# Sums of down weights in attention, moved from VectorE to GpSimd on the odd cores

### What does this kernel compute?

```python
# x: (4, 4096, 2048) f32; attention of 16 heads of 128; FFN with 5632 inner columns and ternary weights
def attn(x, Wq, Wk, Wv, Wo):
    q, k, v = ((x @ W).reshape(B, T, H, Dh) for W in (Wq, Wk, Wv))
    scores = jnp.einsum('bthd,bshd->bhts', q, k) * jnp.tril(ones)     # masked scores are 0, not -inf
    a = jax.nn.softmax(scores / T ** 0.5, axis=-1)
    return jnp.einsum('bhts,bshd->bthd', a, v).reshape(B, T, H * Dh) @ Wo

def ffn(x, gate_w, up_w, down_w, gate_s, up_s, down_s):
    g = (x @ gate_w.T) * gate_s
    u = (x @ up_w.T) * up_s
    return ((silu(g) * u) @ down_w.T) * down_s

x = x + layernorm(attn(layernorm(x), Wq, Wk, Wv, Wo))
x = x + layernorm(ffn(layernorm(x), gate_w, up_w, down_w, gate_s, up_s, down_s))
```

### What does the change do?

On an odd core the four sums of each unit are issued by GpSimd instead of VectorE, at the same steps of GpSimd's own program, behind its select for two steps ahead, its load of projection weights and its cast of that step. Even cores keep them on VectorE. The name `first`, which was 0, goes away with no effect.

```diff
-        self.first = 0
-        npc = 8 + 44 + 22 - self.late - self.first
-        self.cast_at = {ok[len(ok) * n // npc]: self.first + n for n in range(npc)}
+        npc = 8 + 44 + 22 - self.late
+        self.cast_at = {ok[len(ok) * n // npc]: n for n in range(npc)}
@@ VectorE
-        if g in K.uop:
+        if not odd and g in K.uop:
             unit_forms(*K.uop[g])
         if g < K.ng:
             add_group(g)
@@ GpSimd
+    def unit_forms(u, x):
+        buf = c.unit[odd][u // 2 % 2 if odd else u % 2]
+        B0, B1, B2, B3 = (buf[:, 1024 * k:1024 * k + 1024] for k in range(4))
+        if x == 0:
+            E.wait_ge(S[f"ul{u % 2}"], 16 * (u // 2 + 1))
+            E.tensor_tensor(B0, B1, B0, op=ALU.subtract).then_inc(S["um"], 1)
+        elif x == 1:
+            E.tensor_tensor(B1, B3, B1, op=ALU.subtract).then_inc(S["um"], 1)
+        elif x == 2:
+            E.wait_ge(S["um"], 4 * u + 1)
+            E.tensor_tensor(B3, B3, B0, op=ALU.subtract).then_inc(S["um"], 1)
+        else:
+            E.wait_ge(S["um"], 4 * u + 3)
+            E.tensor_tensor(B2, B2, B3, op=ALU.subtract).then_inc(S["um"], 1)
@@ GpSimd, loop over the steps, behind select(g + 2), w_load
         if g in K.cast_at:
             cast(K.cast_at[g])
+        if odd and g in K.uop:
+            unit_forms(*K.uop[g])
```

More of the change, by code:

```diff
@@ L1663, in pool_program @@
         w_load(n)
-    for n in range(K.first):
-        cast(n)
     select(0)
```

### What did one profiled run look like?

The page is one execution under the profiler, slowest core; times in us unless marked ns, Lnnn a source line. Parts: engine busy times, 40 slices in busy tenths (PEclk is TensorE's granted clock), DMA queues, the critical chain, the costliest instruction groups (busy, mean ns, idle before and its releaser), DMA issues.

```text
span 3497.5 us, 53451 instructions; the slowest of 8 cores (3366.9 to 3497.5 us)
## 1 busy us (share of the span) xinstructions
PE 3386.2 (97%) x17692; PEld 1681.6 (48%) x17692; DVE 2043.0 (58%) x2701; ACT 1322.6 (38%) x1734; POOL 358.0 (10%) x673
## 2 busy tenths in 40 slices
PE   6999999989889999999999999999999999999997
PEld 3444444545445555555544455666444444444443
DVE  3332006778768888887786676666446444433436
ACT  3333116757667777777773321111000222111001
POOL 1100001111111111111111121111000000000002
PEclk9999999999999999999999999999999999999998
DMA  8433514778677676677754569666687776554557
GB/s 209 143 123 106 116 40 64 126 128 143 132 125 152 138 149 142 138 144 92 89 157 150 194 223 283 235 223 250 205 276 236 221 227 204 151 153 149 154 155 269
DMA packets 237698, 578.23 MB, mean 165 GB/s; under 512 B 109744, under 2 KB 126128, under 8 KB 211120
## 3 DMA queue, kind: packets, MB, share of 16 engines
q1 hardware_dynamic: 194016, 402.74, 37.2%
q0 software_dynamic: 21840, 148.91, 23.4%
q10 hardware_dynamic: 21568, 23.08, 1.9%
HBM read 544.26 MB, written 210.76 MB: 216 GB/s over the span
## 4 chain that ended last, share of the span: by engine, by line
PE 89%; DMA 4%; DVE 3%; issue 2%; ACT 1%; POOL 1%; DVEq 0%; POOLq 0%; ACTq 0%; SPq 0%
PE ps L769 26%; PE ps L601 16%; PE ps L822 13%; PE ps L551 12%; PE ps L639 7%; PE ps L619 7%; PE ps L714 6%; DMA sdw<-vh 1%; DVE acc L926 1%; DMA vh<-dwc 1%; DMA wv<-wv 1%; PE ps L516 1%; DMA vh<-vscr 1%; POOL P L1656 1%; ACT P L1407 0%
## 5 line engine op out<-in xcount | busy, mean ns | idle before, releaser
L1407 ACT ACTIVATE P<-ps 128x1024 bf16<-128x1024 f32 (+2 forms) x752 | 738.1, 984 | 390.1 <-PE ps L619 291.2
L926 DVE TENSOR_TENSOR acc<-acc,P 128x1024 f32<-128x1024 f32 (+4 forms) x752 | 743.9, 989 | 80.7 <-ACT P L1407 10.6
L601 PE MATMUL ps<-xT_o,wr_o 128*128 128x512 bf16 (+1 forms) x3072 | 751.4, 371 | 2.3 <-ACT kh L1398 0.4
L769 PE MATMUL ps<-z,gw 128*128 128x512 bf16 x2464 | 532.0, 379 | 0.0
L619 PE MATMUL ps<-qh_o,kh 128*128 128x512 bf16 (+1 forms) x1760 | 435.3, 341 | 25.6 <-ACT P L1407 25.0
L551 PE MATMUL ps<-wv,xT_o 128*128 128x512 bf16 x2048 | 450.5, 381 | 7.9 <-DMA wv<-wv 7.9
L601 PEld LDWEIGHTS ps<-xT_o,wr_o 128*128 128x128 bf16 x3072 | 298.3, 98 | 312.9 <-issue 13.9
L639 PE MATMUL ps<-P,vh 128*128 128x512 bf16 (+1 forms) x1760 | 434.7, 341 | 8.2 <-POOL P L1656 7.8
L769 PEld LDWEIGHTS ps<-z,gw 128*128 128x128 bf16 x2464 | 241.1, 98 | 290.7
L551 PEld LDWEIGHTS ps<-wv,xT_o 128*128 128x128 bf16 x2048 | 199.6, 98 | 244.9 <-issue 12.2
L1656 POOL TENSOR_SCALAR_AFFINE_SELECT P<-P 128x128 bf16<-128x128 bf16 x224 | 155.6, 720 | 1096.6 <-ACT P L1407 1096.6
(11 more groups left out here) (132 smaller groups left out, 2536.6 us busy)
## 6 DMA issues: line engine op xcount, KB each, us to landing
guc<-gu POOLq DMA_DIRECT2D x44, 1024.0 KB, 12.2
gr<-guc SPq DMA_DIRECT2D x44, 1024.0 KB, 8.1
gw<-sgu SPq DMA_DIRECT2D x88, 512.0 KB, 4.6
dw<-sdw SPq DMA_DIRECT2D x80, 512.0 KB, 5.0
sgu<-gs POOLq DMA_DIRECT2D x66, 512.0 KB, 5.4
gw<-guc SPq DMA_DIRECT2D x66, 512.0 KB, 5.3
xs<-x SPq DMA_DIRECT2D x30, 1024.0 KB, 5.5
dw<-dwc SPq DMA_DIRECT2D x60, 512.0 KB, 5.0
```

Of the source, the lines that this page charges most:

```text
L601: t = E.matmul(c.ps[:, b:b + w], c.wr[odd][n % 3][:, i * 128:(i + 1) * 128], xT[:, i, src:src + w], start=i == 0, stop=i == 15)
L769: t = E.matmul(c.ps[:, bk:bk + w].rearrange("p (t c) -> p t c", c=128), wt[:, gu * 1024 + k * 128:gu * 1024 + (k + 1) * 128], zf[:, k], st ...
L926: E.tensor_tensor(c.acc[:, dst:dst + w], c.acc[:, dst:dst + w], P[:, src:src + w], op=ALU.add).then_inc(S["zs"], 1)
L1407: E.activation(c.P[g % 6][:, 0:nc], c.ps[:, b:b + nc], AF.Exp, scale=1.0 / 64.0).then_inc(S["edone"], 1)
```

### What were the times without the change?

| | |
|---|---|
| Time, median of 3 | 3510.34 us (3500.25 to 3671.22) |
| Profiled execution, time | 3499.38 us |
| Its span, slowest core (core 7) | 3497.5 us |
| Spans of the odd cores 1, 3, 5, 7 | 3496.1, 3490.4, 3482.8, 3497.5 us |
| Spans of the even cores 0, 2, 4, 6 | 3382.5, 3371.6, 3367.0, 3366.9 us |
| Busy on core 7: TensorE, VectorE, ScalarE, GpSimd | 97%, 58%, 38%, 10% |
| VectorE busy, 1300 to 1500 us (in attention) | 165.61 of 200 us |
| VectorE busy, 700 to 900 us | 144.86 of 200 us |

### Faster or slower?

Change in run time: +2.7%.

| | before | after |
|---|---|---|
| Median of the runs beside each other | 3505.3 us | 3600.5 us |
| Ratio (95% interval) | | 1.0267 (1.0238 to 1.0296) |
| Spans of the odd cores 1, 3, 5, 7 | 3496.1, 3490.4, 3482.8, 3497.5 us | 3583.8, 3595.3, 3583.6, 3584.1 us |
| Spans of the even cores | 3366.9 to 3382.5 us | 3340.6 to 3348.4 us |

One of the four executions of each kernel (3671.2 and 3990.3 us) was longer at a lower granted clock; all ratios here, those of the experiments too, leave such executions out.

A forecast was written before the change was run, and what follows sets the result against it. The prediction took TensorE to bound the odd cores in attention, not VectorE. From 3505 us it took 20 for the load wait and added 14 for TensorE's lag and late selects: about 3499 us, range 3465 to 3550 us.

The forecast's parts named there:

- The place of the wait for the load: Odd cores in attention: the wait for a unit's load moves from VectorE to GpSimd, saving 10 to 20 us.
- The length of a sum: GpSimd's sum of 1024 columns estimated from its 128-column select at up to 2.3 us, 200 us in all.
- Whether a sum holds VectorE: If a GpSimd sum also holds a VectorE add back, four sums cost VectorE about 9 us within some 14 us.
- what a lag of VectorE costs TensorE: VectorE's 4 us lag stays near the 5 us cushion: TensorE loses 0 to 1 us per unit, about 10 us.
- The place in GpSimd's program: On GpSimd the wait for the load does little harm, as its next select is many steps away; no separate size.
- The rival: Units start beside a fold, where VectorE lacks slack: TensorE loses 4 us each, 90 us, about 3580 us; slower by over 2%: 0.08.
- The selects: GpSimd's selects in attention come late behind the longer sums, costing a few us.

### Why was the prediction wrong?

It said 3499 us, 3465 to 3550, as a gain of 20 us and a loss of 14 us; the kernel took 3600.5 us, 2.67% more than before (interval 2.38% to 2.96%). The main cause of the slowdown: while GpSimd makes a sum, VectorE's adds to the row sums stand still, and now and then its other work, for 170 us in attention, and in the second unit of each head this comes just ahead of a fold of the row sums for which TensorE waits. On core 3 TensorE's waits for folds rose from 3.5 to 63.0 us.

Of the words used: a unit is a block of down weights of 128x4096 for which four sums are made, two units a head and 22 in all. A P buffer, one of six, holds exponentials until VectorE has added them to the row sums and TensorE has multiplied them with v. In a fold VectorE closes the row sums of a block and hands them to TensorE.

- **The place of the wait for the load.** The prediction gave 20 us for taking the wait for a unit's load off VectorE, and nothing for the 60 us of sums. This was right. With the sums on GpSimd made of one column each, the waits kept, the kernel was 0.54% faster than before, 19 us; with the same done on VectorE it took the same time as before (ratio 0.9992) and TensorE kept a wait of 11.1 us.
- **The length of a sum.** Forecast up to 2.3 us, from a select of an eighth of the columns; it took 2.13 us (median of the first sum of a unit), and 201 us in all against 200, with the times in which VectorE held it back. Right. By the Trainium skill, GPSIMD Engine Reference, section 3.1, a sum of two tensors costs about 2.6 cycles an element at 1.2 GHz. That makes 2.2 us as an estimate; the trace agrees.
- **Whether a sum holds VectorE.** Seen as possible, and priced at about 9 us a unit: four sums of 2.3 us, all of it. It was 170 us for 22 units, 7.7 us each. That VectorE is held was right, and the size nearly. With GpSimd occupied by memsets of 157 us in place of the sums, the adds kept their 1226 ns, against 1369 ns beside the sums. So GpSimd's being busy is not what holds an add of two SBUF tiles; the plain difference is that a sum reads SBUF and a memset only writes it. By the Trainium skill, SBUF — State Buffer, section "Who interferes with whom", a VectorE instruction with two inputs in SBUF contends with GpSimd instructions that read SBUF and not with those that only write, and a cast in a two-port mode contends with GpSimd too. By that rule the adds would be free beside memsets and the fold's cast would not. The traces agree with both: the cast's mean rose from 427 to 1646 ns beside memsets, and ran up to 5.0 us. (That this cast is in such a mode is inferred: it takes 0.43 us, the subtraction of the same size behind it 0.69 us.)
- **The step that failed: what a lag of VectorE costs TensorE.** The prediction set the lag of 4 us, which it expected of VectorE in a unit, against a cushion of about 5 us and took 0 to 1 us of TensorE a unit. That cushion was read from a stall in which VectorE had stood 15.94 us and TensorE 10.81 us. But the stall began just as a fold was done, so it showed the slack of the P buffers alone. VectorE's work has a second user with less slack: the fold of a block's row sums, whose result TensorE takes in its own order a few steps later. Sums moved on GpSimd from ahead of this fold to behind it, with the adds stretched just as long (1361 ns), cost 48 us less: 1.29% over the kernel before instead of 2.67%. With the sums alone as the difference (2.67% above against 0.54% below the kernel before), they cost 3.2%, 112 us, 5.1 us a unit, where 14 us for all had been forecast. The first units, whose fold leaves more time, were not free either: with only the first unit of each head on GpSimd the kernel took 0.54% more than before, 19 us, though the load's stall was gone; TensorE stood 1.5 us a head in front of a projection, 16.3 us in all, and its waits for exponentials came to 18.1 us in 17 short pieces.
- **What is left when GpSimd does not read.** With memsets of 1.83 us in place of the sums the kernel still took 0.56% more than before, 39 us more than with memsets of one column. TensorE waited longer for the folds, whose casts were held, and for the next head's v, which is loaded behind the unit. The prediction had no term for either.
- **The place in GpSimd's program.** The prediction read the sums' steps as times. Between its selects for steps 20 and 21 and the second unit's sums GpSimd waited only for a projection of TensorE, and now and then for the unit's load, so it began them ahead of the fold of step 23, although they are written at steps 24 to 30. On VectorE, in program order, they had stood behind that fold.
- **The rival.** The way to slower that the prediction named, sums beside a fold at 4 us of TensorE a unit, 3580 us in all, is near what happened, though the second units of the heads carried most of it; it fell short by 20 us. It was given 8% where the rows of a full VectorE (166 of 200 us busy in the steady part of attention) and of selects and adds stretching each other bore it out more.
- **The selects.** A few us for late ones was about right: TensorE waited 12.9 us for selects, against 7.2 us before, on core 3.

Some 15 of the 101 us that attention lost on core 3 are longer matmuls at a lower granted clock (0.95 in place of 1.00 between 1300 and 1500 us), in stretches where TensorE had pauses: right behind a pause of 7.54 us the clock was 0.50 for the next matmuls. With the second units' sums behind the fold, 10 of the 15 us went. They were no part of the sum.

### What carries over to other kernels?

Before work is moved to GpSimd, list what VectorE does beside it: each of its instructions that reads two SBUF tiles can wait for as long as GpSimd reads, so here the move did not unload VectorE, it stopped it. Price such a stop by the nearest deadline behind it (a fold, a reduction that TensorE takes in order), not by the depth of the buffers, and look up at what time an engine without waits will reach its step. If only a wait for a transfer is the trouble, moving the wait is worth having, here 19 us, but the work behind it should be short.

### What did the runs show of the hardware that was not expected?

- A held instruction of VectorE is often not let in between two of GpSimd that follow each other closely. One add of 1.22 us took 8.07 us, through three sums of 2.1 us, and a load issue of 0.5 us between the first two did not let it in. It was let in before the fourth sum, which waits for the third on a semaphore. On core 3 one add took 5.5 to 8.1 us in this way in 17 of the 22 units.
- In the other five the two engines took turns, one instruction of VectorE to each sum, and each was drawn out by the other. What decides between the two patterns was not tested. One of the five, VectorE above and GpSimd below (the cast, alone, usually takes 0.43 us):

```profile
1213.05 2.42 DVE L933 TENSOR_TENSOR acc<-acc 128x512 f32<-128x512 f32 x1
1215.65 2.08 DVE L947 CAST zhi<-acc 128x512 bf16<-128x512 f32 x1 [0.17 <-DVE acc L933]
...
1211.84 3.09 POOL L1665 TENSOR_TENSOR vh<-vh 128x1024 bf16<-128x1024 bf16 x1
```

- Memsets of GpSimd, which read nothing, left adds of two SBUF tiles at 1226 ns but held a cast of 128x512 for up to 5.0 us, where 0.43 us is usual.
- The even cores, whose program is unchanged, were some 20 to 40 us shorter in the profiled execution after (3366.9 to 3382.5 us before, 3340.6 to 3348.4 us after). In 14 later executions of the kernel before they took 3350 to 3353 us in the mean, so most of that need not be an effect of the change.
